# The last two tiles of an attention block: inverse root, normalising and the overflow check arranged anew

## The chip, the cores and the metric

The kernel runs on one core of one Trainium2 chip. The metric is the device time of the whole program in microseconds. A core has five engines with queues of their own: TensorE (PE; its weight loads are PEld), VectorE (DVE), ScalarE (ACT), GpSimd (POOL) and SyncE (SP), which issues the transfers here. Each takes its instructions in the order of its own program; between engines only semaphores set an order.

## The reference, cut to what matters

One sequence of 4096 rows of 256 channels goes through an attention block and a linear block, each behind a layer norm with modulation:

```
h = layernorm(x) * (1 + ca) + sa
x = x + ga * attention(h)        # 16 heads of 16 channels, causal softmax,
                                 # weights times a decay that ends 512 keys back
h = layernorm(x) * (1 + cb) + sb
x = x + gb * (h @ (W + low_rank).T + b)
layernorm(x) = (x - mean) / sqrt(var + 1e-5)
```

The change concerns the second layer norm (its inverse square root and its normalising) and a check of the softmax sums, both for the last two tiles.

## The kernel before, in words

A first stage makes queries, keys and values and folds the modulation into the weights. `attention_fast`, the stage of interest, works on the 32 tiles of 128 rows in 16 pairs: pair `p` has a far tile `16 + p` and a near tile `15 - p`, so that all pairs have about the same work. It makes one step for each pair and head, 256 in all. TensorE makes scores into three slots of the PSUM tile `s_ps`, VectorE finds a row maximum, ScalarE takes the exponential with its row sum, TensorE transposes the part of the probabilities that the decay leaves, VectorE multiplies by the decay, and every four heads TensorE multiplies by the values.

What is left for a tile once its 16 heads are done is cut into jobs, which are spread over the heads of the next pair: `back` (heads turned to rows; VectorE's `finish` scales by the inverse sums), `y_turn`, `project` (times `wp_g`; VectorE's `residual` adds into `xb`, then `spread` and `statistics` make mean and variance), `n_turn` (transposing the normalised tile; `copy_n` copies it out) and `linear` (times `wf_g`; `result` adds it into `xb`, and SyncE stores it). Between `statistics` and `n_turn`, GpSimd makes the inverse root: `inverse_root` (L1045 to L1054) is three instructions for a first guess from the bits of the number, and four Newton steps of two instructions, all on one column, each waiting for the one before. L1062 normalises into `y_sb`, and L1065 adds the bias row to `xb`. GpSimd takes the far tile first, then the near one, for each pair.

The last pair has no pair behind it. Its jobs run in the same order behind the last step (L1000 to L1004 on TensorE, L1207 to L1212 on VectorE), with nothing beside them.

The kernel takes exponentials with a maximum over part of the keys, so a sum could overflow. VectorE keeps the largest sum of every row in `worst`. At the end it reduces this to a column (L1213), TensorE transposes it into `t_ps` (L1007), VectorE reduces the row (L1216) and writes a flag `redo` (L1217). Behind the stage all engines read the flag, and a slower, exact version runs only if it is set.

Two PSUM buffers order the jobs: `t_ps` (semaphores `turn_full`, `turn_free`) and its upper bank `tail_ps` (`tail_full`, `tail_free`), each used by one job at a time, in the order in which `next_turn` and `next_tail` number them.

Of the kernel before, what the change touches and what calls it, by code (L numbers as in the profile page):

```python
# [5 lines left out]
def bass_adaln_block_kernel(nc, x, w_attn, w_proj, ffn_wT, ffn_b, lora_downT, lora_upT, down_aux, up_auxT,  # L6
# [14 lines left out]
    ALU = mybir.AluOpType  # L21
    ACT = mybir.ActivationFunctionType
    AX_X = mybir.AxisListType.X

    P = 128
# [15 lines left out]
    EPS = 1e-5  # L41
# [153 lines left out]
    with ctx:  # L195
# [431 lines left out]
        def attention_fast():  # L627
# [129 lines left out]
            with s2:  # L757
# [80 lines left out]
                def _(pe):  # L838
# [161 lines left out]
                    for h in range(NH):  # L1000
                        if h in HEAD_JOBS:
                            head_job(*HEAD_JOBS[h], NPAIR - 1)
                        if h in TAIL_JOBS:
                            tail_job(*TAIL_JOBS[h], NPAIR - 1)  # L1004
                    pe.wait_ge(worst_done, 1)
                    pe.wait_ge(turn_free, len(turn_no))
                    nc.tensor.transpose(t_ps[0:1, 0:P], worst_row[:], ident[:]).then_inc(worst_turned, 1)  # L1007

                @block.scalar
                def _(act):  # L1010
# [25 lines left out]
                @block.gpsimd  # L1036
                def _(pool):
                    roots = [0]

                    def chained(ins):  # L1040
                        roots[0] += 1
                        ins.then_inc(root, 1)
                        pool.wait_ge(root, roots[0])

                    def inverse_root(side):  # L1045

                        v, half, y, w = (b[:, side:side + 1] for b in (var_e, var_h, rstd, root_t))
                        chained(nc.gpsimd.tensor_scalar(v, mv2[:, side, 1:2], EPS, None, ALU.add))  # L1048
                        chained(nc.gpsimd.tensor_scalar(half, v, -0.5, None, ALU.mult))
                        chained(nc.gpsimd.tensor_scalar(y.bitcast(mybir.dt.int32), v.bitcast(mybir.dt.int32),  # L1050
                                                        -0.5, 1597463007.0, ALU.mult, ALU.add))
                        for _ in range(4):
                            chained(nc.gpsimd.tensor_scalar(w, y, y, half, ALU.mult, ALU.mult))  # L1053
                            chained(nc.gpsimd.tensor_scalar(y, w, three_halves[:, 0:1], y, ALU.add, ALU.mult))  # L1054

                    chained(nc.gpsimd.memset(three_halves[:], 1.5))
                    for p in range(NPAIR):
                        for side in (FAR, NEAR):
                            pool.wait_ge(stats_done, 2 * p + side + 1)
                            inverse_root(side)  # L1060
                            x2 = xb[:, p % 2, side, :]
                            nc.gpsimd.tensor_scalar(y_sb[:, side, :], x2, mv2[:, side, 0:1], rstd[:, side:side + 1],  # L1062
                                                    ALU.subtract, ALU.mult).then_inc(norm_ready, 1)
                            pool.wait_ge(norm_ready, 2 * p + side + 1)
                            nc.gpsimd.tensor_tensor(x2, x2, f_bias[:], ALU.add).then_inc(bias_added, 1)  # L1065

                smalls = [0]

                @block.vector
                def _(dve):  # L1070
                    def serial(ins):
                        smalls[0] += 1
                        ins.then_inc(small, 1)
                        dve.wait_ge(small, smalls[0])
# [50 lines left out]
                    def copy_y(p):  # L1125
                        dve.wait_ge(tail_full, tail_no["y_turn", NEAR, p] + 1)
                        nc.vector.tensor_copy(tT[:], tail_ps.rearrange("p (s c q) -> p s c q", s=2, c=CH)).then_inc(tail_free, 1)  # L1127

                    def residual(side, p):
                        dve.wait_ge(tail_full, tail_no["project", side, p] + 1)  # L1130
                        if side == FAR:
                            dve.wait_ge(x_tile_loaded[p % 2], 32 * (p // 2 + 1))
                        x2 = xb[:, p % 2, side, :]
                        nc.vector.tensor_tensor(x2, x2, tail_ps[:, 0:C], ALU.add).then_inc(tail_free, 1)  # L1134

                    def spread(side, p):
                        dve.wait_ge(tail_free, tail_no["project", side, p] + 1)
                        nc.vector.bn_stats(q6[:, side, :], xb[:, p % 2, side, :]).then_inc(raw_stats, 1)

                    def statistics(side, p):  # L1140
                        dve.wait_ge(raw_stats, 2 * p + side + 1)
                        nc.vector.bn_aggr(mv2[:, side, :], q6[:, side, :]).then_inc(stats_done, 1)  # L1142
# [10 lines left out]
                    def result(side, p):  # L1153
                        dve.wait_ge(tail_full, tail_no["linear", side, p] + 1)
                        dve.wait_ge(bias_added, 2 * p + side + 1)
                        x2 = xb[:, p % 2, side, :]
                        nc.vector.tensor_tensor(x2, x2, tail_ps[:, 0:C], ALU.add).then_inc(tail_free, 1)  # L1157

                    def head_job(kind, side, p):
                        if kind == "back":  # L1160
                            if side == FAR:
                                factors(p)
                            finish(side, p)
                        else:
                            copy_n(side, p)

                    def tail_job(kind, side, p):
                        if kind == "y_turn":
                            copy_y(p)
                        elif kind == "project":  # L1170
                            residual(side, p)
                        elif kind == "n_turn":
                            copy_n(side, p)
                        else:
                            result(side, p)

                    def row_sums(h, p):
                        if h in (8, 10):
                            spread((h - 8) // 2, p)
                        if h in (9, 11):  # L1180
                            statistics((h - 9) // 2, p)
# [22 lines left out]
                    decay_tail(NEAR, NSTEP - 1)  # L1204
                    group_to_sb(FAR, NSTEP // HG - 1)
                    group_to_sb(NEAR, NSTEP // HG - 1)
                    for h in range(NH):  # L1207
                        row_sums(h, NPAIR - 1)
                        if h in HEAD_JOBS:
                            head_job(*HEAD_JOBS[h], NPAIR - 1)  # L1210
                        if h in TAIL_JOBS:
                            tail_job(*TAIL_JOBS[h], NPAIR - 1)  # L1212
                    nc.vector.tensor_reduce(out=worst_row[:], in_=worst[:], axis=mybir.AxisListType.XY, op=ALU.max  # L1213
                                            ).then_inc(worst_done, 1)
                    dve.wait_ge(worst_turned, 1)
                    serial(nc.vector.tensor_reduce(out=worst_row[0:1, :], in_=t_ps[0:1, 0:P], axis=AX_X, op=ALU.max))  # L1216
                    serial(nc.vector.tensor_scalar(redo[:], worst_row[0:1, :], SUM_LIMIT, None, ALU.is_gt))  # L1217

        def attention_full():
# [676 lines left out]
```

## Time and profile before

| what | us |
|---|---|
| median of 3 runs | 1506.9 (1505.77 to 1508.43) |
| the profiled execution, its own time | 1504.86 |
| its span, first to last instruction | 1502.3 |
| busy in the span: PE, ACT, DVE, POOL | 1263.3, 1298.8, 1000.9, 204.2 |
| mean granted TensorE clock | 0.970 |

The span is what the profiler's times count from and to; the profiled execution's own time is 2.6 us longer. Most of the span is the 256 steps, which end at about 1467; what follows is the last pair's finish. Lines are those of the kernel before; a queue's name with a q (SPq) means its sequencer, not its datapath.

### The profile page before, as it was taken

To read this page: it belongs to the slowest core of one execution; us is meant where nothing else is said; L and a number is where in the kernel's file an instruction comes from. 1 tells how busy PE (TensorE), PEld (TensorE's weight loads), DVE (VectorE), ACT (ScalarE), POOL (GpSimd) and SP (SyncE) were. 2 spreads that over 40 slices of the span, in tenths; PEclk is the share of its full clock that TensorE was granted. 3 is DMA by queue.
4 is the path that set the end of the run, shared out by engine and by line. 5 is a ranking of instruction groups with operands and counts; after the bars stand their busy time and mean duration, and the time that the engine had idled before them with its cause. 6 is when DMAs were issued, how large, how long until landed. Compare 5 with 4: busy or idle time off the path is not lost.

```text
span 1502.3 us, 28806 instructions
## 1 busy us (share of the span) xinstructions
PE 1263.3 (84%) x11067; PEld 745.0 (50%) x11067; DVE 1000.9 (67%) x2058; ACT 1298.8 (86%) x2628; POOL 204.2 (14%) x429
## 2 busy tenths in 40 slices
PE   7994588989888898888888998988898888887774
PEld 5552345555555555555555555555555444444432
DVE  4843477777777777777777777777776766665452
ACT  2552699999999999999999999999999999999880
POOL 0331000110202020202011020202020201111022
PEclk9996799999999999999999999999999999999996
DMA  4797300000000000000000000000000000000000
GB/s 154 240 302 263 106 12 12 19 26 19 15 19 14 23 19 26 19 25 19 26 19 23 17 14 22 16 26 19 26 16 25 15 26 15 26 15 19 8 4 13
DMA packets 94448, 64.63 MB, mean 43 GB/s; under 512 B 59595, under 2 KB 89570, under 8 KB 94306
## 3 DMA queue, kind: packets, MB, share of 16 engines
q1 hardware_dynamic: 94306, 62.75, 14.1%
q8 instruction: 87, 1.43, 0.4%
q14 instruction: 55, 0.45, 0.1%
HBM read 41.74 MB, written 20.97 MB: 42 GB/s over the span
## 4 chain that ended last, share of the span: by engine, by line
PE 39%; DVE 27%; ACT 13%; issue 9%; POOL 1%; SPq 0%; DMA 0%; ACTq 0%; DVEq 0%
PE fast_s_ps L853 13%; DVE fast_negmax L1082 12%; PE fast_t_ps L902 10%; ACT fast_s_ps L1029 8%; DVE fast_probsT L1101 7%; PE fast_t_ps L871 5%; PE fast_t_ps L887 5%; ACT fast_probs L1029 5%; PE fast_t_ps L931 4%; DVE fast_probsT L1091 4%; DVE fast_y_sb L1120 1%; DVE fast_xb L1134 1%; DVE fast_xb L1157 1%; PE fast_t_ps L913 1%; DVE fast_tT L1127 1%
## 5 line engine op out<-in xcount | busy, mean ns | idle before, releaser
L1029 ACT ACTIVATE fast_s_ps<-fast_s_ps,fast_negmax 128x1024 f32<-128x1024 f32 (+4 forms) x768 | 786.6, 1026 | 12.4 <-PE fast_s_ps L853 11.7
L853 PE MATMUL fast_s_ps<-k_stack,fast_q_stack 96*128 96x512 bf16 (+3 forms) x2448 | 643.2, 354 | 118.1 <-ACT fast_probs L1029 83.5
L1029 ACT ACTIVATE fast_probs<-fast_s_ps,fast_negmax 128x640 f32<-128x640 f32 (+7 forms) x512 | 431.7, 843 | 62.1 <-DVE fast_negmax L1082 57.8
L1082 DVE TENSOR_REDUCE fast_negmax<-fast_s_ps 128x1 f32<-128x640 f32 (+4 forms) x512 | 397.9, 777 | 35.9 <-PE fast_s_ps L856 20.2
L1091 DVE TENSOR_TENSOR fast_probsT<-fast_t_ps,fast_dec_c 128x384 f32<-128x384 f32 (+2 forms) x512 | 276.6, 540 | 202.8 <-PE fast_t_ps L871 202.7
L853 PEld LDWEIGHTS fast_s_ps<-k_stack,fast_q_stack 96*128 96x128 bf16 x2448 | 202.4, 98 | 321.4 <-ACT fast_probs L1029 137.2
L871 PE MATMUL fast_t_ps<-ident,fast_probs 128*128 128x128 f32 x1488 | 252.0, 276 | 29.4 <-DVE fast_y_sb L1120 20.8
L1101 DVE TENSOR_TENSOR fast_probsT<-fast_t_ps,fast_dec_c 128x256 f32<-128x256 f32 x464 | 192.4, 415 | 114.7 <-PE fast_t_ps L887 114.7
L871 PEld LDWEIGHTS fast_t_ps<-ident,fast_probs 128*128 128x128 f32 x1488 | 171.8, 142 | 84.1 <-DVE fast_y_sb L1120 28.1
L887 PE MATMUL fast_t_ps<-ident,fast_probs 128*128 128x128 f32 x912 | 195.9, 295 | 19.9 <-DVE fast_tT L1127 6.4
L902 PE MATMUL fast_t_ps<-fast_probsT,fast_vals 128*16 128x128 f32 x4800 | 179.8, 275 | 23.4 <-DVE fast_probsT L1101 21.9
L1029 ACT ACTIVATION_READ_ACCUMULATOR fast_s_ps<-fast_s_ps,fast_negmax 128x1 f32 x768 | 163.6, 213 | 0.0
L1048 POOL TENSOR_SCALAR fast_var_e<-fast_mv 128x1 f32<-128x1 f32 x32 | 7.3, 228 | 1129.5 <-DVE fast_mv L1142 1129.4
L887 PEld LDWEIGHTS fast_t_ps<-ident,fast_probs 128*128 128x128 f32 x912 | 97.2, 141 | 118.7 <-DVE fast_yT_sb L1107 47.9
L902 PEld LDWEIGHTS fast_t_ps<-fast_probsT,fast_vals 128*16 128x16 f32 x4800 | 109.1, 96 | 71.3 <-DVE fast_probsT L1101 45.8
L856 PE MATMUL fast_s_ps<-causal,ident_b 128*128 128x128 bf16 x512 | 113.3, 221 | 0.0
L1029 ACT ACTIVATION_READ_ACCUMULATOR fast_probs<-fast_s_ps,fast_negmax 128x1 f32 x512 | 104.2, 203 | 0.0
L856 PEld LDWEIGHTS fast_s_ps<-causal,ident_b 128*128 128x128 bf16 x512 | 49.8, 97 | 54.9 <-issue 1.4
L392 ACT CAST part<-kq 128x2048 bf16<-128x2048 f32 x8 | 15.2, 1898 | 39.7 <-issue 20.2
L404 POOL TENSOR_TENSOR part<-kq,part 128x2048 bf16<-128x2048 f32 (+1 forms) x8 | 32.0, 4000 | 103.2 <-ACT part L392 103.2
L1054 POOL TENSOR_SCALAR fast_rstd<-fast_root_t,fast_three_halves,fast_rstd 128x1 f32<-128x1 f32 x128 | 44.0, 344 | 12.9
L1053 POOL TENSOR_SCALAR fast_root_t<-fast_rstd,fast_var_h 128x1 f32<-128x1 f32 x128 | 44.0, 344 | 12.9
(110 smaller groups left out, 723.7 us busy)
## 6 DMA issues: line engine op xcount, KB each, us to landing
parts_d<-part SPq DMA_DIRECT2D x24, 512.0 KB, 4.3
k_stack<-parts_d SPq DMA_DIRECT2D x96, 128.0 KB, 3.0
fast_q_stack<-parts_d SPq DMA_DIRECT2D x384, 32.0 KB, 2.1
fast_vals<-v_d SPq DMA_DIRECT2D x36, 128.0 KB, 2.5
xs<-x_dram SPq DMA_DIRECT2D x8, 512.0 KB, 6.6
v_d<-w SPq DMA_DIRECT2D x8, 512.0 KB, 5.7
fast_xb<-x_dram SPq DMA_DIRECT2D x32, 128.0 KB, 2.1
out_dram<-fast_xb SPq DMA_DIRECT2D x32, 128.0 KB, 2.0
```

The lines of the kernel that those rows point to most:

```text
L853: last = nc.tensor.matmul(s_ps[:, n % SLOTS, o:o + w], q, k_stack[:, h, P * b0 + o:P * b0 + o + w], start=True, stop=not diag)
L856: last = nc.tensor.matmul(s_ps[:, n % SLOTS, o + w - P:o + w], ident_b[:], causal[:], start=False, stop=True)
L871: last = nc.tensor.transpose(t_ps[:, P * b:P * (b + 1)], probs[:, side, lo:lo + P], ident[:])
L887: last = nc.tensor.transpose(tail_ps[:, P * (b - HEAD):P * (b - HEAD + 1)], probs[:, side, lo:lo + P], ident[:])
L902: last = nc.tensor.matmul(g_ps[TC * j:TC * j + HD, :], vals[:, side, (i + 1 - nb + b) % VT, HD * (h + j):HD * (h + j + 1)], probsT[:, turn ...
L931: last = nc.tensor.matmul(tail_ps[:, 0:C], tT[:, side, cc, :], weights[:, cc, :], start=(cc == 0), stop=(cc == CH - 1))
L1029: nc.scalar.activation(dst, src, ACT.Exp, bias=negmax[:, p % 2, side, h:h + 1], scale=-1.0, accum_out=sums[:, p % 2, side, h, c:c + 1]).th ...
L1053: chained(nc.gpsimd.tensor_scalar(w, y, y, half, ALU.mult, ALU.mult))
L1054: chained(nc.gpsimd.tensor_scalar(y, w, three_halves[:, 0:1], y, ALU.add, ALU.mult))
L1082: nc.vector.tensor_reduce(out=negmax[:, p % 2, side, h:h + 1], in_=s_ps[:, n % SLOTS, max(0, cols - P * WIN):cols], axis=AX_X, op=ALU.min) ...
L1091: nc.vector.tensor_tensor(probsT[:, turned(side, s), 0:n, :], t_ps[:, 0:P * n].rearrange("p (b q) -> p b q", q=P), dec_c[:, WIN - nb:WIN - ...
L1101: nc.vector.tensor_tensor(probsT[:, turned(side, s), HEAD:nb, :], tail_ps[:, 0:P * (nb - HEAD)].rearrange("p (b q) -> p b q", q=P), dec_c[ ...
```

## The change

GpSimd's loop leaves out the last pair, except for its two bias additions. For that pair VectorE makes the inverse root itself, directly behind the statistics of each tile, and normalises; its order becomes residual, spread, statistics, root, normalising for the far tile, then for the near one, then both copies and both results. A Newton step's instructions become scalar-tensor-tensor operations: one with the scalar `half` read from memory, one with the immediate 1.5. The first reduction of the check moves ahead of the residuals on VectorE, its transposition behind the last `project` product (head 9 in the list of jobs) on TensorE, and it writes into the score tile `s_ps` in place of `t_ps`.

```diff
@@ TensorE
-                    pe.wait_ge(worst_done, 1)
-                    pe.wait_ge(turn_free, len(turn_no))
-                    nc.tensor.transpose(t_ps[0:1, 0:P], worst_row[:], ident[:]).then_inc(worst_turned, 1)
+                        if h == 9:
+                            pe.wait_ge(worst_done, 1)
+                            nc.tensor.transpose(s_ps[0:1, 0, 0:P], worst_row[:], ident[:]).then_inc(worst_turned, 1)
@@ GpSimd
-                    for p in range(NPAIR):
+                    for p in range(NPAIR - 1):
                         for side in (FAR, NEAR):
                             pool.wait_ge(stats_done, 2 * p + side + 1)
                             inverse_root(side)
...
+                    for side in (FAR, NEAR):
+                        pool.wait_ge(norm_ready, 2 * (NPAIR - 1) + side + 1)
+                        x2 = xb[:, (NPAIR - 1) % 2, side, :]
+                        nc.gpsimd.tensor_tensor(x2, x2, f_bias[:], ALU.add).then_inc(bias_added, 1)
@@ VectorE
+                    def inverse_root(side):
+                        v, half, y, w = (b[:, side:side + 1] for b in (var_e, var_h, rstd, root_t))
+                        serial(nc.vector.tensor_scalar(v, mv2[:, side, 1:2], EPS, None, ALU.add))
+                        serial(nc.vector.tensor_scalar(half, v, -0.5, None, ALU.mult))
+                        serial(nc.vector.tensor_scalar(y.bitcast(mybir.dt.int32), v.bitcast(mybir.dt.int32),
+                                                       -0.5, 1597463007.0, ALU.mult, ALU.add))
+                        for _ in range(4):
+                            serial(nc.vector.scalar_tensor_tensor(w, y, half, y, ALU.mult, ALU.mult))
+                            serial(nc.vector.scalar_tensor_tensor(y, w, 1.5, y, ALU.add, ALU.mult))
@@ VectorE, behind the last step
-                    for h in range(NH):
-                        row_sums(h, NPAIR - 1)
-                        if h in HEAD_JOBS:
-                            head_job(*HEAD_JOBS[h], NPAIR - 1)
-                        if h in TAIL_JOBS:
-                            tail_job(*TAIL_JOBS[h], NPAIR - 1)
+                    p = NPAIR - 1
+                    for side in (FAR, NEAR):
+                        head_job("back", side, p)
+                    copy_y(p)
                     nc.vector.tensor_reduce(out=worst_row[:], in_=worst[:], axis=mybir.AxisListType.XY, op=ALU.max
                                             ).then_inc(worst_done, 1)
+                    for side in (FAR, NEAR):
+                        residual(side, p)
+                        spread(side, p)
+                        statistics(side, p)
+                        dve.wait_ge(stats_done, 2 * p + side + 1)
+                        inverse_root(side)
+                        nc.vector.tensor_scalar(y_sb[:, side, :], xb[:, p % 2, side, :], mv2[:, side, 0:1], rstd[:, side:side + 1],
+                                                ALU.subtract, ALU.mult).then_inc(norm_ready, 1)
+                    for side in (FAR, NEAR):
+                        copy_n(side, p)
+                    for side in (FAR, NEAR):
+                        result(side, p)
                     dve.wait_ge(worst_turned, 1)
-                    serial(nc.vector.tensor_reduce(out=worst_row[0:1, :], in_=t_ps[0:1, 0:P], axis=AX_X, op=ALU.max))
+                    serial(nc.vector.tensor_reduce(out=worst_row[0:1, :], in_=s_ps[0:1, 0, 0:P], axis=AX_X, op=ALU.max))
                     serial(nc.vector.tensor_scalar(redo[:], worst_row[0:1, :], SUM_LIMIT, None, ALU.is_gt))
```

## Rows read from the trace of the kernel before

**Rows 1.** Busy time by stretch, the finish: stretch, length, engines, granted clock, DMA.
```profile
core 0: us, PE busy (x) PEld busy (x) DVE busy (x) ACT busy (x) POOL busy (x), PEclk, DMA share, GB/s
...
1478.10:1490.50 12.40, 2.11 (x6) 0.90 (x4) 1.45 (x4) 0.00 (x0) 10.01 (x25) 0.50 0.00 0
1490.50:1496.10 5.60, 4.44 (x10) 2.66 (x10) 1.32 (x4) 0.00 (x0) 0.72 (x1) 0.50 0.07 23
1496.10:1502.30 6.20, 0.37 (x1) 0.08 (x1) 0.47 (x3) 0.00 (x0) 0.00 (x0) 0.50 0.10 30
```

**Rows 2.** Chain of waits that ended last: start, duration in us, engine, tile, line.
```profile
1477.89 0.19 DVE fast_mv L1142
...
1478.16 0.24 POOL fast_var_e L1048
...
1482.63 1.26 POOL fast_y_sb L1062
...
1483.96 0.72 POOL fast_xb L1065
...
1484.78 0.24 POOL fast_var_e L1048
...
1489.25 1.26 POOL fast_y_sb L1062
...
1490.55 0.69 PE fast_t_ps L944 x2
...
1495.63 0.42 DVE fast_xb L1157
```

**Rows 3.** Timeline of the finish: start, duration, engine, line, what; idle before it.
```profile
1476.97 0.42 DVE L1134 TENSOR_TENSOR fast_xb<-fast_xb,fast_t_ps 128x256 f32<-128x256 f32 x1 [2.17 <-PE fast_t_ps L931]
...
1477.45 2.08 PE L931 MATMUL fast_t_ps<-wp_g,fast_tT 128*128 128x256 f32 x4 [0.51 <-DVE fast_xb L1134]
...
1479.56 0.42 DVE L1134 TENSOR_TENSOR fast_xb<-fast_xb,fast_t_ps 128x256 f32<-128x256 f32 x1 [1.49 <-PE fast_t_ps L931]
...
1480.48 0.18 DVE L1142 BATCH_NORM_AGGREGATE fast_mv<-fast_q 128x2 f32<-128x6 f32 x1
...
1484.66 0.42 DVE L1151 COPY fast_tT<-fast_t_ps 128x256 f32<-128x256 f32 x1 [4.00 <-PE fast_t_ps L944]
...
1495.97 0.18 DVE L1213 TENSOR_REDUCE fast_worst_row<-fast_worst 128x1 f32<-128x32 f32 x1
...
1496.92 0.14 DVE L1217 TENSOR_SCALAR redo<-fast_worst_row 1x1 int32<-1x1 f32 x1
```

**Rows 4.** The store queue's last wait: its line, min/median/max ns, first and last start.
```profile
L835 SPq EVENT_SEMAPHORE  x1: 17/17/17, 1497.8 to 1497.8; - x1
```

**Rows 5.** The end of the block, its line: VectorE's drain.
```profile
L757 DVEq DRAIN  x1: 17/17/17, 1497.3 to 1497.3; - x1
```

**Rows 6.** Timeline of VectorE's first instructions, each waiting for the one ahead.
```profile
2.87 0.17 DVE L426 TENSOR_SCALAR tmp_c<-tmp_c 128x2 f32<-128x2 f32 x1 [1.87 <-ACT tmp_c L354]
...
3.27 0.16 DVE L428 TENSOR_TENSOR sil<-cnd,tmp_c 128x2 f32<-128x2 f32 x1
```

**Rows 7.** VectorE by form, one scalar from memory: busy us, mean ns, idle before.
```profile
L473 DVE TENSOR_SCALAR w<-w,mod_c 128x256 f32<-128x256 f32 x2 | 0.7, 347 | 0.0
...
L430 DVE TENSOR_SCALAR kq<-ones_t,sil 128x128 f32<-128x128 f32 x2 | 0.5, 284 | 0.0
```

**Rows 8.** Stage one's normalising line, two scalars from memory: min/median/max ns.
```profile
L448 DVE TENSOR_SCALAR xn<-xs,mv,rsd x32: 405/409/4164, 13.1 to 102.9; 128x256 f32<-128x256 f32 x32
```

**Rows 9.** Timeline of stage one: VectorE beside GpSimd additions.
```profile
38.75 5.14 DVE L448 TENSOR_SCALAR xn<-xs,mv,rsd 128x256 f32<-128x256 f32 x4
39.51 4.23 POOL L404 TENSOR_TENSOR part<-kq,part 128x2048 bf16<-128x2048 f32 x1 [39.08 <-ACT part L392]
...
64.93 4.08 POOL L404 TENSOR_TENSOR part<-kq,part 128x2048 bf16<-128x2048 f32 x1 [8.85 <-ACT part L392]
67.38 1.40 DVE L435 BATCH_NORM_STATS2 st<-xs 128x6 f32<-128x256 f32 x4 [2.62 <-DMA xs<-x_dram]
```

## The prediction

> **What bounds the kernel now.** I looked first for the stretch that the change can touch. It begins where the last softmax unit is done and only the serial finish of the last two tiles is left. The busy times by stretch [rows 1] split this finish from the end of the far tile's statistics on: 12.4 us of inverse root and normalising, 5.6 us of the linear stage, and 6.2 us behind the last result. In the 12.4 us stretch GpSimd is busy for 10.01 us, TensorE for 2.11 and VectorE for 1.45, and ScalarE does nothing: one engine's dependent chain is the bound there. The granted TensorE clock is 0.50 in all three (the 1.2 GHz level); the change takes nothing from TensorE's work ahead of them, so I leave the clock as shown.
>
> Next the chain of waits [rows 2]. From the end of the far statistics (1477.89 + 0.19 = 1478.08) it runs on GpSimd without a break. The far root lasts from 1478.16 to 1482.63 (4.47 us for 11 dependent instructions, 0.41 each with the gap), the far normalising takes 1.26, then comes the far bias addition (0.72), which only the far result needs much later, then the near root from 1484.78 to 1489.25 and the near normalising, which ends at 1490.51. So 1490.51 − 1478.08 = 12.43 us pass between the far statistics and the near normalised tile. The two roots stand one behind the other although the timeline has the near statistics done at 1480.66 [rows 3]: the near tile waits 4.1 us for GpSimd. Behind it follow the near transposition (0.69), the far linear product, its addition, the near product and its addition, which ends at 1495.63 + 0.42 = 1496.05 [rows 2].
>
> Last I looked at what stands behind that addition. The near store's result is what the store queue waits for, until 1497.8; the check of the sums writes its flag at 1496.92 + 0.14 = 1497.06, and VectorE has drained at 1497.3 [rows 3 to 5]. So the store, not the check, leads to the block's end.
>
> **The change part by part.**
>
> Removed from the path: the 12.43 us on GpSimd.
>
> Added on VectorE, per tile: three single-column operations with immediate scalars, four scalar-tensor-tensor operations with one scalar read from memory, four with an immediate, each waiting for the one ahead, and one normalising instruction with two scalars from memory.
>
> Single-column steps: no row has the scalar-tensor-tensor form. The nearest are the first VectorE instructions of the program, on 2 columns, each waiting for the one ahead by semaphore: a tensor-scalar at 2.87 (0.17 us), one more instruction, and a tensor-tensor at 3.27 (0.16 us), so two steps in 0.40 and 0.20 us for one [rows 6]. That is my price for the three first operations and for the four with an immediate. A scalar read from memory costs more: with one such scalar 128 columns take 284 ns and 256 take 347 [rows 7], so 63 ns per 128 columns, and none would take about 221 ns, which is some 55 ns over the 0.17 us of the immediate form. I take 0.25 us for the four steps with one. A root is then 3 × 0.20 + 4 × 0.25 + 4 × 0.20 = 2.40 us. Bounds: from below, no price for the scalar at all, 11 × 0.20 = 2.20 us; from above, the 4.47 us that GpSimd needs for it. I take 2.40, because the semaphore step of 0.20 is VectorE's own on nearly the same shape.
>
> Normalising: the same form with two scalars on 128x256 is seen 32 times, median 409 ns [rows 8]: 0.41 us against 1.26.
>
> In the new order VectorE does far residual, statistics, root and normalising, then the same for the near tile. The near project product ends at 1477.45 + 2.08 = 1479.53 [rows 3], before VectorE comes to it, so it lies hidden behind the far root. The near residual, spread and statistics, which ran while GpSimd worked, now stand in the chain: 1479.56 to 1480.48 + 0.18, 1.10 us [rows 3]. The sum from 1478.08: gap 0.03, root 2.40, normalising with its gap 0.44, near residual to statistics 1.10, gap 0.03, root 2.40, normalising 0.41: 6.81 us, so the near normalised tile is ready at 1484.89 in place of 1490.51. **Gain 12.43 − 6.81 = 5.62 us.**
>
> What waits behind: the far transposition needs the far normalised tile (1480.92) and, since it writes the same bank, the near residual, now behind the far root, at about 1481.4; it ends near 1482.1 and nobody needs it before VectorE's far copy. That copy starts only behind the near normalising and ends near 1485.3, while TensorE is still on the near transposition (1484.93 to 1485.62); so it is hidden, and the far product follows as before. If that cover went, it would cost at most the copy, 0.42 us [rows 3]. The two bias additions stay on GpSimd (0.72 each [rows 2]): the far one ends near 1481.8, the near one near 1485.7, both ahead of the far result near 1487.3, which moves 5.62 us earlier with all behind it. No transfer is added or moved except the two last stores, which follow their results.
>
> The check: its first reduction (0.18 us [rows 3]) goes into VectorE's wait for the far project product. Its transposition goes behind the near project product, where TensorE is idle for over a microsecond. It now writes the score bank, whose last reader was done before the finish began. Only the last reduction and the comparison stay behind the near result. As the store ends 0.5 us or more after them already, this part is worth 0. From above it could give 1497.06 − 1496.05 = 1.01 us if the flag, not the store, released the end; the rows exclude that [rows 3 to 5]. Added cost: none, while the wait of 2.17 us ahead of the far residual [rows 3] covers the reduction; uncovered it would cost 0.18. GpSimd's and VectorE's code ahead of the finish stays as it is.
>
> The sum: the profiled execution took 1504.86 us for a span of 1502.3 (2.6 around it), so the new one is 1504.86 − 5.62 = 1499.2. It was 2.0 us below the median of the three runs; against that, 1506.9 − 5.62 = **1501.3 us** is my number.
>
> **The rivals.**
>
> *A held VectorE.* GpSimd's far bias addition now runs beside VectorE's near tile. In stage one a group of four VectorE normalisings took 5.14 us while a GpSimd addition of 4.23 us ran beside it, and one instruction of that line lasted 4164 ns in place of 409; the spread instructions, four in 1.40 us beside another such addition, were not held [rows 8, 9]. So if the far bias came late enough to meet the near root's first steps, VectorE would stand for up to its 0.72 us: gain 4.90, 1502.0 us. Against it: by my times the bias is over at 1481.8 and the near root begins at 1482.1; before that only the residual (one operand in PSUM) and statistics stand beside it. The Trainium skill's "SBUF — State Buffer", section "Who interferes with whom", says that VectorE's two-port forms and its operations with two SBUF inputs exclude a GpSimd operation that reads SBUF, the later one being blocked for the whole of the other. By that rule the near root's scalar-tensor-tensor steps could be held; the trace agrees for the normalising form.
>
> *Steps as dear as GpSimd's.* If a single-column step with its wait costs VectorE what it costs GpSimd, the stretch is 2 × 4.47 + 2.01 (the rest of my sum) = 10.95 us, the gain is only 1.48 (the bias addition off the path and the faster normalising) and the time 1505.4. For it: the form is not in the trace. Against it: the 0.20 us step.
>
> *Slower.* VectorE takes its work in order, so the near residual now stands behind the far root. If a step cost over (12.43 − 2.01) / 22 = 0.47 us, the new chain would be longer than the old one; at 0.61 us it would be slower by 3 us, at 1510. It would need three times the 0.20 us of the rows, and no VectorE row with so little data comes near.
>
> *Cheaper steps.* With no price for scalars from memory the gain is 6.02, 1500.9 us; this lies in the forecast's own range.
>
> *Hidden anyway.* That the last store or the check, not the near tile, sets the end is excluded: the store is issued on the result.
>
> **How the numbers follow.** A median of three can tell about 0.2% (3.0 us) from no change. Chances: forecast (gain 5.2 to 6.1) 0.73; held VectorE or another loss below a microsecond (gain 4.2 to 5.2) 0.11; dear steps, gain 1 to 4: 0.12, of which three quarters fall within 0.2%; slower 0.03; no measurable change for some other reason 0.01. This gives faster 0.87, same 0.10, slower 0.03. The runs shown lie 1.1 below to 1.5 above their median, and I let the new median move by about as much around 1500.8 to 1502.7. With half of the dear cases that makes 1498.7 to 1504.4; it leaves out the 1505.4 of the rival and everything slower.
>
> **What would show it.** Right: eleven VectorE instructions per tile of 0.16 to 0.25 us in about 2.4 us; GpSimd with two additions alone in the finish; the near transposition 6.8 us behind the far statistics; result additions, store and end the same distance behind it as before; the check's first reduction and transposition inside waits. Wrong: a scalar-tensor-tensor step above 0.35 us, a near root step lengthened beside a GpSimd addition, the far product waiting for the far copy, or a longer stretch behind the last result.

## The result, and the profile after

The changed kernel takes 1496.9 us (median of 9 runs, 1494.15 to 1502.86) against 1505.87 us of the kernel before in the same jobs (9 runs, 1500.71 to 1508.43). The ratio of the means (1497.97 and 1505.37) is 0.9951 with a 95% interval of 0.9934 to 0.9968: 7.4 us faster, between 4.8 and 9.9. The medians are 9.0 us apart. The profiled execution took 1496.69 us for a span of 1494.8, 7.5 us less than the span of before.

The busy times by stretch, cut at the end of the far statistics, the near normalised tile and the near result, as in [rows 1]:

```profile
core 0: us, PE busy (x) PEld busy (x) DVE busy (x) ACT busy (x) POOL busy (x), PEclk, DMA share, GB/s
1475.80:1482.50 6.70, 2.35 (x7) 1.08 (x5) 5.79 (x29) 0.00 (x0) 0.72 (x1) 0.50 0.00 0
1482.50:1488.00 5.50, 4.45 (x10) 2.64 (x10) 1.52 (x5) 0.00 (x0) 0.72 (x1) 0.50 0.07 24
1488.00:1494.80 6.80, 0.00 (x0) 0.00 (x0) 0.35 (x3) 0.00 (x0) 0.00 (x0) 0.50 0.08 27
```

The 12.4 us stretch has become 6.7 us, and VectorE is its busy engine, 5.79 us. The linear stage is as long as it was. The last stretch is 6.8 us where it was 6.2. It differs between profiles of the same code: 6.2 to 6.4 us in the profiles of the experiments with the finish of before, 6.3 to 6.8 in those of the changed kernel. A few tenths may thus belong to the change; that is not shown either way.

The timeline of the same part, which answers to [rows 2, 3]:

```profile
1475.64 0.18 DVE L1147 BATCH_NORM_AGGREGATE fast_mv<-fast_q 128x2 f32<-128x6 f32 x1
1475.85 0.15 DVE L1185 TENSOR_SCALAR fast_var_e<-fast_mv 128x1 f32<-128x1 f32 x1
...
1478.22 0.41 DVE L1235 TENSOR_SCALAR fast_y_sb<-fast_xb,fast_mv,fast_rstd 128x256 f32<-128x256 f32 x1
1478.55 0.41 DVE L1139 TENSOR_TENSOR fast_xb<-fast_xb,fast_t_ps 128x256 f32<-128x256 f32 x1
1478.71 0.72 POOL L1070 TENSOR_TENSOR fast_xb<-fast_xb,f_bias 128x256 f32<-128x256 f32 x1 [32.25 <-DVE fast_y_sb L1235]
...
1479.67 0.15 DVE L1185 TENSOR_SCALAR fast_var_e<-fast_mv 128x1 f32<-128x1 f32 x1
...
1480.24 0.22 DVE L1190 SCALAR_TENSOR_TENSOR fast_root_t<-fast_rstd,fast_var_h 128x1 f32<-128x1 f32 x1
...
1482.03 0.42 DVE L1235 TENSOR_SCALAR fast_y_sb<-fast_xb,fast_mv,fast_rstd 128x256 f32<-128x256 f32 x1
1482.36 0.42 DVE L1156 COPY fast_tT<-fast_t_ps 128x256 f32<-128x256 f32 x1
1482.50 0.29 PEld L944 LDWEIGHTS fast_t_ps<-ident,fast_y_sb 128*128 128x128 f32 x2 [3.13 <-DVE fast_y_sb L1235]
...
1487.60 0.42 DVE L1162 TENSOR_TENSOR fast_xb<-fast_xb,fast_t_ps 128x256 f32<-128x256 f32 x1 [2.23 <-PE fast_t_ps L931]
```

The reader is to see three distances. The far root runs from 1475.85 to 1478.22, 2.37 us (4.47 on GpSimd). From the far statistics (1475.83) to the end of the near normalising (1482.46 in the chain of waits) are 6.63 us, where 12.43 were. And from there to the near result's end (1488.02) are 5.56 us, as before (5.54). GpSimd's far bias ends at 1479.43, 0.24 us ahead of the near root.

The groups by form give the price of a step (busy us, mean ns, idle before):

```profile
L1190 DVE SCALAR_TENSOR_TENSOR fast_root_t<-fast_rstd,fast_var_h 128x1 f32<-128x1 f32 x8 | 1.8, 219 | 0.3
L1191 DVE SCALAR_TENSOR_TENSOR fast_rstd<-fast_root_t,fast_rstd 128x1 f32<-128x1 f32 x8 | 1.3, 159 | 0.3
...
L1185 DVE TENSOR_SCALAR fast_var_e<-fast_mv 128x1 f32<-128x1 f32 x2 | 0.3, 154 | 0.1
```

219 ns with a scalar from memory, 159 and 154 without one.

So the finish accounts for 5.8 of the 7.5 us of the two profiled executions. Another 2.25 us were won ahead of it, in the loop, which the change does not touch: the far statistics end at 1478.08 before and at 1475.83 after. (The last stretch gives 0.5 us back.) The busy times of two stretches of the loop, first of the kernel before, then of the changed one, show where:

```profile
1395.00:1410.00 15.00, 12.54 (x89) 6.68 (x88) 6.96 (x16) 12.21 (x25) 0.00 (x0) 0.77 0.01 2
1450.00:1460.00 10.00, 7.21 (x38) 4.17 (x38) 3.73 (x10) 7.06 (x14) 0.00 (x0) 0.83 0.04 14
```
```profile
1395.00:1410.00 15.00, 11.30 (x103) 5.71 (x102) 7.71 (x18) 14.36 (x31) 0.00 (x0) 1.00 0.01 2
1450.00:1460.00 10.00, 7.58 (x46) 3.95 (x46) 4.71 (x11) 8.59 (x19) 0.00 (x0) 1.00 0.04 14
```

In the execution of before the granted TensorE clock is 0.77 and 0.83 in these stretches (part of each at the 1.2 GHz level); in that of the changed kernel it is full. ScalarE is busy for 2.15 and 1.53 us less in them. This is the question that the experiments had to settle: does the change keep the clock up, or do such falls come by chance?

### The profile page after: what moved, and what is told of

Its sections match the earlier page's. It is cut to its first block, busy times and chain, and to the rows that moved or that the text cites. A ratio compares the mean times of both kernels' runs of the same rounds, so it can differ in the third digit from the quotient of the medians.

```text
span 1494.8 us, 28805 instructions
## 1 busy us (share of the span) xinstructions
PE 1260.0 (84%) x11067; PEld 743.4 (50%) x11067; DVE 1005.5 (67%) x2082; ACT 1297.9 (87%) x2628; POOL 193.9 (13%) x405
## 4 chain that ended last, share of the span: by engine, by line
PE 39%; DVE 28%; ACT 13%; issue 9%; SPq 0%; DMA 0%; ACTq 0%; DVEq 0%
PE fast_s_ps L853 13%; DVE fast_negmax L1087 12%; PE fast_t_ps L902 10%; ACT fast_s_ps L1030 8%; DVE fast_probsT L1106 7%; PE fast_t_ps L887 5%; PE fast_t_ps L871 5%; ACT fast_probs L1030 5%; PE fast_t_ps L931 4%; DVE fast_probsT L1096 4%; DVE fast_y_sb L1125 1%; DVE fast_xb L1139 1%; DVE fast_xb L1162 1%; DVE fast_tT L1132 1%; PE fast_t_ps L913 1%
## 5 line engine op out<-in xcount | busy, mean ns | idle before, releaser
L1030 ACT ACTIVATION_READ_ACCUMULATOR fast_s_ps<-fast_s_ps,fast_negmax 128x1 f32 x768 | 163.8, 213 | 0.0
L1055 POOL TENSOR_SCALAR fast_rstd<-fast_root_t,fast_three_halves,fast_rstd 128x1 f32<-128x1 f32 x120 | 40.9, 341 | 12.0
L1054 POOL TENSOR_SCALAR fast_root_t<-fast_rstd,fast_var_h 128x1 f32<-128x1 f32 x120 | 40.9, 340 | 12.0
```

The lines of the kernel that those rows point to most:

```text
L1030: nc.scalar.activation(dst, src, ACT.Exp, bias=negmax[:, p % 2, side, h:h + 1], scale=-1.0, accum_out=sums[:, p % 2, side, h, c:c + 1]).th ...
```

## The experiments

Theory A was: the gain is the finish alone, 5.8 us; the rest of the 7.4 us are falls of the clock that come and go in any execution. Theory B: the changed code makes the loop faster too. Theory C: the moved check has a share. All ratios are to the kernel before, timed beside the run in question.

**The kernel before against itself, twice** (no edit).

> The kernel before, unchanged, timed against itself. Theory A (what the change gains lies in the finish alone, and the 2.3 us by which the profiled loop was shorter after the change are falls of TensorE's granted clock inside the loop, which come and go from execution to execution): ratio 1.000 within 0.002, single executions spread over 6 to 9 us, time and mean granted clock of the executions on one line, and a profile whose loop has other falls of the clock than the first one's. Theory B (the changed code itself shortens the loop): single executions within 3 us of each other, and the loop of this profile ends at 1467.7 us as before, with the same falls of the clock at 1395 to 1410 and 1450 to 1460 us.

> The kernel before, unchanged, in another set of executions. If a fall of the granted clock in the loop costs about 0.37 us for each us at the lower level and comes by chance: ratio 1.000 within 0.002, executions again on the line of time against time at half clock, a median anywhere from 1503 to 1507.

Ratios 1.0003 (0.9989 to 1.0017) and 0.9999 (0.9987 to 1.0012). Single executions of the kernel before in the experiments, 88 with those that served as the measure there, lie between 1500.26 and 1513.06, with a mean of 1504.55 and a median of 1504.82. Those with a mean granted clock of 0.974 took 1501.07 us on average (9), those with 0.970 took 1506.02 (23). The profiles have 12.35 and 12.36 us from far statistics to near tile, as ever. The first (span 1507.1) has the same finish, but its loop ends 4.5 us later than that of the first execution of before. One stretch of it:

```profile
1388.00:1408.00 20.00, 15.84 (x78) 8.39 (x78) 8.96 (x23) 15.22 (x32) 0.00 (x0) 0.69 0.14 37
```

The same code with the clock at 0.69 over 20 us: more time at the lower level than the first execution had in its two falls. So the falls differ between executions of the same code, and a profile's loop can be 4 us longer or shorter for them. Theory A's ratio and its line of time against clock held here; the spread was wider than its 6 to 9 us (9.8 over the first run's twelve executions).

**The changed kernel again, twice** (no edit).

> The changed kernel, unchanged, timed again. Theory A: 0.9963 (5.2 to 5.8 us) with an interval that reaches from about 0.995 to 0.998; executions at the same mean granted clock as one of the kernel before differ from it by 5 to 6 us once the 0.002 is added that the longer finish at half clock takes from the mean. Theory B: 0.995 again (7.4 us), and a loop that ends 2.3 us earlier than that of the kernel before in the same job.

> The changed kernel again. Theory A: the difference of 7.2 us met twice is 5.8 us of the finish and the rest chance in the loop's clock, so over all executions together the gain falls towards 5.8, and the profile has 6.6 us from the far statistics to the near normalised tile once more. Theory B (something besides the finish is faster): again 7 us or more.

Ratios 0.9952 (0.9934 to 0.9971) and 0.9964 (0.9949 to 0.9979). Profiles: 6.61 and 6.62 us from far statistics to near tile. The first of these two profiles decides about the loop. It is the changed kernel, and it has the two falls of the first execution of before:

```profile
1395.00:1410.00 15.00, 12.03 (x87) 6.65 (x88) 5.76 (x15) 12.06 (x26) 0.00 (x0) 0.77 0.00 0
1450.00:1460.00 10.00, 8.25 (x43) 4.46 (x42) 4.09 (x10) 7.33 (x17) 0.00 (x0) 0.83 0.04 13
```

Its loop, from the first row maximum (161.57) to the end of the far statistics (1476.50), takes 1314.9 us. The first execution of before took 1314.3 (163.80 to 1478.08), the changed kernel without the falls 1311.2 (164.67 to 1475.83). With the same falls the loop is thus as long in either kernel. The 2.25 us are the 3.1 us of the falls, less the 0.9 us by which the changed kernel's loop had begun later.

Over all 27 executions the mean is 1498.08, 6.5 us under the 88 of the kernel before, with a standard error of 0.6 on that difference. The first gain (7.2 us) was above what theory A gave, the second (5.4) was not: as the executions gather, the gain falls from 7.4 towards 5.8. The mean granted clock is 0.9712 over the 88 and 0.9732 over the 27; the 0.002 between them is what the shorter finish alone gives, as the next lines work out, so the change does not keep the loop's clock up.

The mean clock lets one compare like with like. The finish of before has 5.8 us more at the lower level, which alone takes 5.8 / 2 / 1500 = 0.002 from the mean. So an execution of before at 0.973 has the same loop as one of the changed kernel at 0.975: 1502.34 (21 executions) against 1496.55 (7), 5.8 us; 0.974 against 0.976 gives 6.2, 0.971 against 0.973 gives 6.7, 0.970 against 0.972 gives 7.5 (3 executions only). A line through all of them puts the difference at the same loop clock at 6.3 us, give or take 0.4. Of this 5.8 is the finish, and half a microsecond is left, hardly more than the error. Part of it stands behind the near result or outside the span: from the near result's end, the rest of the program's own time is 8.8 to 8.9 us in the four profiles with the finish of before and 8.3 to 8.8 in the ten others, 0.3 us less on average. What takes that time, and whether the code sets it, stays open. A gain of 2 us in the loop by the code (theory B) is out.

**Root alone: the check left at the end, in its old buffer.**

```diff
-                        if h == 9:
-                            pe.wait_ge(worst_done, 1)
-                            nc.tensor.transpose(s_ps[0:1, 0, 0:P], worst_row[:], ident[:]).then_inc(worst_turned, 1)
+                    pe.wait_ge(worst_done, 1)
+                    pe.wait_ge(turn_free, len(turn_no))
+                    nc.tensor.transpose(t_ps[0:1, 0:P], worst_row[:], ident[:]).then_inc(worst_turned, 1)
...
+                    nc.vector.tensor_reduce(out=worst_row[:], in_=worst[:], axis=mybir.AxisListType.XY, op=ALU.max
+                                            ).then_inc(worst_done, 1)
                     dve.wait_ge(worst_turned, 1)
```

> Only the inverse root and normalising of the last pair go to VectorE; the check of the sums stays at the end, in its old buffer. Theory A (the check is worth nothing, since the last store ends later): the same as the whole change, 5.2 to 5.8 us under the kernel before; near normalised tile 6.6 us behind the far statistics, the flag written about 1 us behind the last addition, the store's wait ending 1.75 us behind it. Rival C (the moved check carries part of the gain): about 1 us less gain than the whole change.

0.9955 (0.9938 to 0.9972), the same as the whole change within its interval. The flag is written 1.01 us behind the last addition again, and the end of the block shows that nobody waits for it: VectorE has drained at 1491.0, ahead of the store queue's wait and drain.

```profile
L835 SPq EVENT_SEMAPHORE  x1: 17/17/17, 1491.5 to 1491.5; - x1
```
```profile
L757 DVEq DRAIN  x1: 17/17/17, 1491.0 to 1491.0; - x1
...
L757 SPq DRAIN  x1: 7/7/7, 1491.7 to 1491.7; - x1
```

**Check alone: inverse root and normalising of the last pair stay on GpSimd** (the kernel before, with the check's three steps moved).

```diff
+                        if h == 9:
+                            pe.wait_ge(worst_done, 1)
+                            nc.tensor.transpose(s_ps[0:1, 0, 0:P], worst_row[:], ident[:]).then_inc(worst_turned, 1)
-                    pe.wait_ge(worst_done, 1)
-                    pe.wait_ge(turn_free, len(turn_no))
-                    nc.tensor.transpose(t_ps[0:1, 0:P], worst_row[:], ident[:]).then_inc(worst_turned, 1)
...
+                        if h == 5:
+                            nc.vector.tensor_reduce(out=worst_row[:], in_=worst[:], axis=mybir.AxisListType.XY, op=ALU.max
+                                                    ).then_inc(worst_done, 1)
```

> Only the check moves; inverse root and normalising of the last pair stay on GpSimd. Theory A: ratio 1.000 within 0.002, 12.43 us from the far statistics to the near normalised tile as before. Rival C: 1 us faster. Theory B in the form that the moved check or the code's new layout shortens the loop: 2 us faster with an unchanged finish.

0.999 (0.9973 to 1.0006). The chain's end and the store queue's wait:

```profile
1495.49 0.42 DVE fast_xb L1157
...
1496.13 0.14 DVE redo L1218
```
```profile
L835 SPq EVENT_SEMAPHORE  x1: 17/17/17, 1497.6 to 1497.6; - x1
```

The flag stands 0.36 us behind the last addition instead of 1.01, and the store queue's wait ends 1.7 us behind it as ever; 12.35 us from far statistics to near tile. The ratio's interval alone would leave room for 1 us. At the same mean clock, however, the twelve executions are 0.1 us under the 88, give or take 0.5: theory C, which asked for 1 us, falls.

**Eight Newton steps instead of four** (a longer root that gives the same number).

```diff
-                        for _ in range(4):
+                        for _ in range(8):
```

> The changed kernel with eight Newton steps in place of four in the two roots on VectorE (four more give the same number again). The price theory (a step of 0.25 and 0.20 us, all of it on the path): each root 1.8 us longer, 10.2 us from the far statistics to the near normalised tile in place of 6.6, everything behind it the same, and the program 3.6 us slower than the changed kernel, about 2 to 3 us faster than the kernel before. If the root were partly hidden behind the near project product or the far transposition, the stretch would grow by less, 1.8 us for the near root alone.

The stretch is 10.21 us, 3.58 more, and what stands behind it is the same (5.56). The ratio to the kernel before is 0.9978 (0.9964 to 0.9992), and the mean of its 10 executions is 1501.52, 3.4 us above the changed kernel's. The chain of waits, far normalising and near normalising (start, us):

```profile
1475.53 0.19 DVE fast_mv L1147
...
1479.90 0.41 DVE fast_y_sb L1235
...
1485.51 0.42 DVE fast_y_sb L1235
```

The far normalising starts 4.18 us behind the statistics, not 2.39. Both roots count in full: nothing hides them.

**GpSimd kept busy beside the near root.**

```diff
+                        if side == FAR:
+                            pool.wait_ge(stats_done, 2 * (NPAIR - 1) + NEAR + 1)
                         pool.wait_ge(norm_ready, 2 * (NPAIR - 1) + side + 1)
...
+                        if side == FAR:
+                            nc.gpsimd.tensor_tensor(probs[:, 0, 0:3 * C], probs[:, 0, 0:3 * C], probs[:, 1, 0:3 * C], ALU.add)
```

> The changed kernel with GpSimd kept busy beside the near root: its far bias addition waits for the near statistics, and behind it stands an addition of 768 columns on a buffer that is no longer used (the output is the same). If VectorE's single-column scalar-tensor-tensor steps are held by a GpSimd addition as the normalising form was in stage one, the near root grows from 2.37 us by up to the 0.72 us of the bias and by most of the about 2.1 us of the other addition, and the near normalised tile comes 7 to 9 us behind the far statistics. If they are not held, it stays at 6.6 us, and only the near normalising instruction (two ports) can be held.

8.18 us from far statistics to near tile. There is one execution only (1499.54 us), so its trace is read and not its time. The timeline of the near root:

```profile
1481.04 0.72 POOL L1072 TENSOR_TENSOR fast_xb<-fast_xb,f_bias 128x256 f32<-128x256 f32 x1 [33.35 <-DVE fast_mv L1151]
1481.19 0.15 DVE L1190 TENSOR_SCALAR fast_var_h<-fast_var_e 128x1 f32<-128x1 f32 x1
1481.38 0.15 DVE L1191 TENSOR_SCALAR fast_rstd<-fast_var_e 128x1 int32<-128x1 int32 x1
1481.57 0.22 DVE L1194 SCALAR_TENSOR_TENSOR fast_root_t<-fast_rstd,fast_var_h 128x1 f32<-128x1 f32 x1
1481.72 1.80 POOL L1074 TENSOR_TENSOR fast_probs<-fast_probs 128x768 f32<-128x768 f32 x1
1481.82 1.72 DVE L1195 SCALAR_TENSOR_TENSOR fast_rstd<-fast_root_t,fast_rstd 128x1 f32<-128x1 f32 x1
1483.58 0.22 DVE L1194 SCALAR_TENSOR_TENSOR fast_root_t<-fast_rstd,fast_var_h 128x1 f32<-128x1 f32 x1
```

A step that takes 0.16 us took 1.72: it started beside GpSimd's addition (1481.72 to 1483.52) and ended with it. The single-column steps with immediate scalars beside the bias were not held. The first scalar-tensor-tensor step (1481.57) was not visibly held either: it took its usual 0.22 us, nearly all of it beside the end of the bias addition. So the held VectorE of the rivals does occur, shown here for one step with two inputs from SBUF. The Trainium skill's "SBUF — State Buffer", section "Who interferes with whom", has it that a VectorE instruction with two SBUF inputs contends with a GpSimd instruction that reads SBUF, and it calls the port pair that they share an exclusive lock. The held step agrees with this, with 1.72 us beside 1.80; the step at 1481.57 does not show it. In the change itself the two did not meet: its bias was over (1479.43) 0.24 us ahead of the near root, and 0.8 us ahead of the root's first step with two inputs (1480.24).

**The far root left on GpSimd, the near one on VectorE, side by side.**

```diff
+                    pool.wait_ge(stats_done, 2 * (NPAIR - 1) + FAR + 1)
+                    inverse_root(FAR)
+                    nc.gpsimd.tensor_scalar(y_sb[:, FAR, :], x2, mv2[:, FAR, 0:1], rstd[:, FAR:FAR + 1],
+                                            ALU.subtract, ALU.mult).then_inc(norm_ready, 1)
...
-                        inverse_root(side)
+                    inverse_root(NEAR)
...
-                                                ALU.subtract, ALU.mult).then_inc(norm_ready, 1)
+                                                ALU.subtract, ALU.mult).then_inc(near_norm, 1)
```

> The far root and normalising of the last pair stay on GpSimd, the near ones go to VectorE, side by side. If the two engines do not disturb each other: near normalised tile 5.4 us behind the far statistics, far one 5.8, the rest as in the changed kernel, so within 0.3 us of it. If an instruction of the one is held by the other (VectorE's near normalising beside GpSimd's far one of 1.25 us, or the two-input root steps beside GpSimd's), the near tile comes at 6.2 us or later, and the split is no better or worse than both on VectorE.

0.997 (0.9955 to 0.9986). The near tile is ready 5.56 us behind the far statistics, near the 5.4 of undisturbed engines; the near result ends about 6.7 us behind that, 12.25 in all, against about 12.2 with both on VectorE. Three rows of the timeline:

```profile
1481.18 1.26 POOL L1074 TENSOR_SCALAR fast_y_sb<-fast_xb,fast_mv,fast_rstd 128x256 f32<-128x256 f32 x1
1481.43 0.32 DVE L1201 SCALAR_TENSOR_TENSOR fast_rstd<-fast_root_t,fast_rstd 128x1 f32<-128x1 f32 x1
1481.79 0.41 DVE L1245 TENSOR_SCALAR fast_y_sb<-fast_xb,fast_mv,fast_rstd 128x256 f32<-128x256 f32 x1
```

Beside GpSimd's normalising, one step took 0.32 us in place of 0.16, and VectorE's own normalising kept its 0.41. Beside GpSimd's single-column root steps, VectorE's steps kept their 0.22 and 0.16. Of the two cases put down ahead, the one in which VectorE's normalising is held did not come; spans on GpSimd are rough, so why it was not stays open. The split wins nothing, as the far product now waits for GpSimd, whose normalising ends at 1482.44.

**The far product ahead of the near transposition, its copy on ScalarE.**

```diff
+                        if h == 13:
+                            tail_job(*TAIL_JOBS[h], NPAIR - 1)
+                            head_job(*HEAD_JOBS[h], NPAIR - 1)
+                            continue
...
+                    act.wait_ge(tail_full, tail_no["n_turn", FAR, NPAIR - 1] + 1)
+                    nc.scalar.copy(tT[:, FAR], tail_ps[:, 0:C].rearrange("p (c q) -> p c q", c=CH)).then_inc(tail_free, 1)
...
-                    for side in (FAR, NEAR):
-                        copy_n(side, p)
-                    for side in (FAR, NEAR):
-                        result(side, p)
+                    result(FAR, p)
+                    copy_n(NEAR, p)
+                    result(NEAR, p)
```

> The changed kernel with one more step off the path: ScalarE, idle in the finish, copies the far transposed tile as soon as it is there, and TensorE does the far linear product ahead of the near transposition, while VectorE is at the near root. If the near chain alone sets the end: near normalised tile still 6.6 us behind the far statistics, near result 3.8 us behind that in place of 5.6, the program 1.8 us faster than the changed kernel. If the far result on VectorE delays the near copy, or ScalarE's copy is late, half of that.

0.9942 (0.9924 to 0.996). The near tile is ready 6.62 us behind the far statistics, and the near result ends 3.78 us behind that, not 5.56. At the same loop clock its six executions are 1.7 us under the changed kernel's, give or take 0.7 (expected 1.8). The timeline shows the far product within the near root:

```profile
1483.94 0.37 ACT L1041 COPY fast_tT<-fast_t_ps 128x256 f32<-128x256 f32 x1 [14.57 <-PE fast_t_ps L944]
...
1484.36 2.07 PE L931 MATMUL fast_t_ps<-wf_g,fast_tT 128*128 128x256 f32 x4 [0.46 <-ACT fast_tT L1041]
...
1486.17 0.41 DVE L1241 TENSOR_SCALAR fast_y_sb<-fast_xb,fast_mv,fast_rstd 128x256 f32<-128x256 f32 x1
...
1489.95 0.42 DVE L1168 TENSOR_TENSOR fast_xb<-fast_xb,fast_t_ps 128x256 f32<-128x256 f32 x1 [2.16 <-PE fast_t_ps L931]
```

**The same with three Newton steps instead of four, twice.**

```diff
-                        for _ in range(4):
+                        for _ in range(3):
```

> As the run before it, with three Newton steps in place of four in the last pair's two roots (a shorter computation; three steps reach the same rounding). Price theory: 0.45 us less for each root, near normalised tile 5.7 us behind the far statistics; the end then waits for the far product too, so 2.4 us faster than the changed kernel in all, 8 us faster than the kernel before.

> The version with the early far product and three Newton steps again: its finish is 2.7 us shorter than the changed kernel's and 8.4 us shorter than the kernel before's; with more executions the ratio should come to 0.9944 from the 0.995 first measured, if that was the loop's clock.

0.995 (0.9936 to 0.9964) and 0.9939 (0.992 to 0.9957). Both profiles have the near tile at 5.72 and 5.73 us and the near result about 3.8 us behind it, so the finish is 2.7 us shorter than the changed kernel's. The mean of the 12 executions is 1496.65, 1.4 us under that of the changed kernel with a standard error of about 1: the shorter finish is shown by the profiles, and the mean alone does not yet tell the two apart. At the same loop clock, by the line above, it is 3.1 us faster (give or take 0.6). This is the best version of the study.

## Why the prediction was right and wrong

**The finish, term by term.** The mechanism was right. What GpSimd's chain cost (12.43 us) was read from rows. In its place I had 6.81 us and the profile has 6.63. A root: 2.40 foretold, 2.37 and 2.36 found. The three prices behind it held: 0.20 for an immediate (0.19 to 0.20 from start to start), 0.25 with a scalar from memory (0.25), though the form itself was in no row. Normalising 0.41, as in [rows 8]. The term that was too large is the normalising "with its gap 0.44": VectorE started the near residual 0.33 us behind the normalising's start, ahead of its end. The gain of the finish was 5.8 us against 5.62.

**The check.** Worth 0, as foretold, by the store that ends later [rows 4, 5]; both half-changes agree with it.

**The cover.** The near project product lay hidden beside the far root, the far copy ended (1482.78) ahead of the near transposition's end, both biases were in time. The rival of dear steps is out: with steps of GpSimd's price the stretch would have been 10.95 us, and it was 6.63.

**The step that failed** is in the last part: "against that, 1506.9 − 5.62 = 1501.3 us is my number", and "I let the new median move by about as much around". The measured median is 1496.9, below the range's 1498.7. The base was too high by 2 us: 1506.9 was the median of three executions of a kernel whose 88 executions have a median of 1504.82. And the spread that I let the new median have was that of these three, 2.7 us from end to end, while single executions spread over 13 us, and the medians of the changed kernel's three sets were 1496.9, 1497.39 and 1497.68, all below the range. (The lower end is not even the sum described: 1500.8 − 1.1 is 1499.7, and the range goes to 1498.7.) In means, the 4.4 us of the miss are 2.3 of base (1506.9 against 1504.55), 0.9 of gain (6.5 in place of 5.62, of which the finish has 0.2), and 1.2 by which the median of these nine executions lies under the mean of all 27.

What I should have read stood in the profile of before. "So I leave the clock as shown" was said of the finish, and I looked at the granted clock only there; what the clock of the loop adds or takes by chance stood in no term. That loop had two falls, 0.77 over 15 us and 0.83 over 10 us, some 10 us at the lower level in all (2 × 0.23 × 15 + 2 × 0.17 × 10), and they cost about 3 us: the far statistics came 2.25 us later than in the changed kernel's execution, although the loop had begun 0.9 us earlier (its first row maximum is at 163.8 and 164.7 us). Stage one varies as well: two profiles of the changed kernel begin the loop at 164.67 and 161.57 us. Two such falls in a loop that had run at the full clock for 1200 us ahead of them (183.8 to 1383.8) were the sign that the median of a few would move by microseconds.

## What to carry to other kernels

A chain of single-column steps that wait for each other costs a nearly fixed price per step, so it is worth putting on the engine with the cheaper step and counting steps: here 0.41 us on GpSimd, 0.19 to 0.25 on VectorE, and all of it on the path. Before a level is forecast from a few executions, read the granted clock over the whole span: what an engine clock takes by chance belongs into the range, and the gain itself is better given as a difference than as a level. And where work moves next to another engine's, look at the margin, not only at the order: the near root's first two-input step began 0.8 us behind an addition of a kind that held such a step for 1.72 us in an experiment.

## What the runs showed of the hardware that was not expected

- Falls of the granted TensorE clock to the 1.2 GHz level inside a loop in which TensorE is about 87% busy (1122.7 of 1290 us in the first profile of before). They differ between executions of one program, yet the same two (0.77 over 1395 to 1410 us, 0.83 over 1450 to 1460) stand in a profile of either kernel. Executions of the kernel before at a mean of 0.970 and of 0.974 differ by 5 us.
- A VectorE step of one column, 0.16 us, held for 1.72 us by a GpSimd addition, while VectorE's normalising of 256 columns (0.41 us) beside GpSimd's normalising (1.26 us) was not.
- From the last store's end to the span's end 4.5 to 5.0 us pass, with either kernel (4.5, 4.7 and 4.6 with the kernel before, 5.0, 4.6 and 4.9 with the changed one).
